# Edge attributes as two fp16 parts, turned by TensorE instead of by the DMA engines

### What is the reference?

```python
def _egnn_conv(x, src, dst, edge_attr, W_msg, W_edge, W_root, b):
    msg = x[src] @ W_msg + edge_attr @ W_edge
    agg = jax.ops.segment_max(msg, dst, num_segments=x.shape[0])
    agg = jnp.where(jnp.isneginf(agg), 0.0, agg)
    return agg + x @ W_root + b
...
c1 = jax.nn.leaky_relu(_egnn_conv(X, src, dst, edge_attr, W1_msg, W1_edge, W1_root, b1))
c2 = jax.nn.leaky_relu(_egnn_conv(c1, src, dst, edge_attr, W2_msg, W2_edge, W2_root, b2))
```

### Which lines change?

- Attributes are scaled by a power of two (`edge_scales`) and cut into two fp16 parts. Four groups of 32 columns hold the first part twice and the rest twice; against them stands one weight tile of 128 rows, two groups with the first part of the weights and two with their rest. So one matmul with 128 rows replaces two with 96.
- VectorE makes the rest in one operation (two before); ScalarE makes both copies of the first part in one operation, and copies the rest.
- TensorE turns the 8 rows of a unit three ahead, at the head of its step, into PSUM; ScalarE copies them from there straight into the tile that the matmul reads, and stores them for the second layer, which loads them with a plain DMA. The first layer no longer stores untransposed parts, nor loads attributes.
- The scale needs a bound of the attributes: ScalarE sums their magnitudes during the build (49 chunks of 128x1024, 512 KB each, loaded for this).
- The node table is cut in four pieces (6, 10, 16 and 17 tiles) where it was two, and the first tile of a product waits for each piece where it needs it.
- In the build, three of the eight paired comparisons of 128x768 for a tile are made as two of 128x384.

```diff
@@ -52,6 +52,7 @@
 BLOCK = 32
 BLOCKS = HALF // BLOCK
 PAIR = 2
+SPLIT_PAIRS = (1, 4, 6)
 
...
@@ -195,7 +200,7 @@
                                 kind="Internal").ap() for ph in range(PHASES)]
-        perm_d = nc.dram_tensor("sorted_attr_scratch", (LINES * UNIT, P), BF16, kind="Internal").ap()
...
@@ -291,9 +298,9 @@
 
         hot = carve(P, [2, CT, UNIT], F16)
         lines = carve(P, [UR, 2, UNIT], BF16)
-        attr_t = carve(P, [UR, UNIT], BF16)
+        attr_t = carve(P, [UR, UNIT], F16)
         found = carve(P, [2, 2 * 4, D])
-        cut_rest = carve(P, [2, 8, DE])
+        ident_h = carve(P, [P], F16)
         assert used[0] <= RING * ABLK // 2
...
@@ -414,6 +424,7 @@
+        attr_banks = [psX[:, b * QUAD:(b + 1) * QUAD].bitcast(F16).rearrange("q (r p) -> q r p", p=P) for b in range(2)]
...
@@ -550,6 +566,7 @@
         NODE_HALVES = [(0, SPLIT), (SPLIT, NT)]
+        CUTS = [(0, 6), (6, 16), (16, 32), (32, NT)]
...
@@ -715,10 +749,11 @@
                              raw_d[ph][bass.ds(at, UNIT), DE:DE + 2].rearrange("(p r) c -> p r c", p=P)[:, 0:1, :]
                              ).then_inc(c_raw[m], 16)
 
-            def load_unit(v, m):
-
-                sp.dma_start_transpose(attr_t[:, m, :].unsqueeze(1), perm_d[bass.ds(v * UNIT, UNIT), :]
-                                       ).then_inc(c_unit[m], 16)
+            def load_unit(v, m, i):
+
+                if i == 1:
+                    sp.dma_start(attr_t[:, m, :], attr_d[bass.ds(v, 1), :, :].rearrange("a q e -> q (a e)")
+                                 ).then_inc(c_unit[m], 16)
                 sp.dma_start(lines[:, m, :, :].rearrange("p k e -> p (k e)"),
                              lines_d[bass.ds(v, 1), :, :].rearrange("a k e -> (a k e)").partition_broadcast(P)
...
@@ -1022,16 +1059,18 @@
                 nc.tensor.transpose(psT[0:1, 0:P], peak[:, :], ident[:, :]).then_inc(s_peakt, 1)
                 pe.wait_ge(s_peak, 2 * k + 2)
                 nc.tensor.matmul(psM[:, 0:2], ones[0:1, :], powers[:, :], start=True, stop=True).then_inc(s_peakt, 1)
-                pe.wait_ge(s_rest, 2 * (k + 1))
 
             def product(k):
 
                 spread_scales(k)
+                first_tiles = [t0 for t0, _ in CUTS]
 
                 def tile(i, r, landed):
                     pe.wait_ge(s_at[r], landed)
                     pe.wait_ge(s_dev, i * RING + (NT * k + r + 1))
                     for t in range(NT):
+                        if r == 0 and t in first_tiles:
+                            pe.wait_ge(s_rest, len(CUTS) * k + first_tiles.index(t) + 1)
                         last = nc.tensor.matmul(psF[r % 2][:, 0:PARTS * D], adj[:, r, t, :],
                                                 parts[:, t, :, :].rearrange("p s d -> p (s d)"),
...
@@ -1120,11 +1166,11 @@
                     if u0 >= 2:
                         pe.wait_ge(c_scan, u * 2 + (slots + h - 3))
                     if h == 0:
-                        pe.wait_ge(c_unit[m], k_ * 32 + 32 * (53 * i + 1))
+                        if i == 0:
+                            pe.wait_ge(c_attr, u + 1)
+                        pe.wait_ge(c_unit[m], unit_count(i, k_))
                     cols = slice(h * QUAD, (h + 1) * QUAD)
-                    for part in range(PARTS):
-                        nc.tensor.matmul(bank[0:D, :], edge_w[:, part, :], attr_t[0:3 * DE, m, cols],
-                                         start=(part == 0), stop=False)
+                    nc.tensor.matmul(bank[0:D, :], edge_w[:, 0, :], attr_t[:, m, cols], start=True, stop=False)
                     if h == 0:
                         pe.wait_ge(c_hot, u + ((UNITS + 1) * i + 1))
...
@@ -1142,13 +1188,29 @@
                                                    ident[0:D, 0:D])
                     last.then_inc(c_back, 1)
 
+                def turn_attr(v, v0, m):
+                    split = split_by[phase_of(v0)][0]
+                    pe.wait_ge(c_copied, v + 1)
+                    if v0 >= 2:
+                        pe.wait_ge(c_attr, v - 1)
+                    for r in range(8):
+                        last = nc.tensor.transpose(attr_banks[v0 % 2][:, r, :], split[:, m, r, :], ident_h)
+                    last.then_inc(c_turned, 1)
+
                 def step(u, u0, m, k_, gs, at, n):
+                    if i == 0:
+                        turn_attr(u + 3, u0 + 3, (m + 3) % UR)
                     for h in range(2):
                         messages(u, u0, m, k_, gs[h], h)
                         if u0 >= 1:
                             turn(u * 2 + (h - 2), h)
 
+                if i == 0:
+                    for v in range(3):
+                        turn_attr(v, v, v)
                 all_units(pe, step)
+                if i == 0:
+                    turn_attr(UNITS + 3, UNITS + 3, (UNITS + 3) % UR)
                 turn(2 * UNITS - 2, 0)
...
@@ -1245,7 +1307,7 @@
 
                 table = H if k == 2 else V
                 act.wait_ge(s_scales, k + 1)
-                for t0, t1 in NODE_HALVES:
+                for t0, t1 in CUTS:
                     nc.scalar.activation(parts[:, t0:t1, 0, :], table[:, t0:t1, :], ACT.Copy, scale=scales[:, 0:1]
                                          ).then_inc(s_cut, 1)
...
@@ -1258,6 +1320,10 @@
                         act.wait_ge(s_win, d * WPT + (j + 5))
                         nc.scalar.copy(built[:, buf, :, j * W:(j + 1) * W],
                                        banks[j % 4][:, 0:NT * W].rearrange("p (t w) -> p t w", w=W)).then_inc(s_wev, 1)
+                        if j == WPT // 2:
+                            act.wait_ge(e_at[buf], turn * 16 + 16)
+                            nc.scalar.activation(attr_chunk[buf], attr_chunk[buf], ACT.Abs,
+                                                 accum_out=attr_sums[:, bass.ds(d, 1)]).then_inc(e_summed, 1)
                     act.wait_ge(s_wev, d * WPT + (WPT + 4))
                     act.dma_start(adj_tile(d), built[:, buf, :, :].rearrange("p t c -> p (t c)")
...
@@ -1295,38 +1361,52 @@
                 def first_part(v, v0, m, landed):
                     split, raw = split_by[phase_of(v0)][0], raw_by[phase_of(v0)][m]
                     act.wait_ge(c_raw[m], landed)
-                    nc.scalar.copy(split[:, m, :, 0:DE], raw[:, 1:9, 0:DE].bitcast(F32)).then_inc(c_top, 1)
-
-                def second_part(v, v0, m):
+                    nc.scalar.activation(split[:, m, :, :].rearrange("p r (a c) -> p r a c", a=2)[:, :, :, 0:DE],
+                                         raw[:, 1:9, 0:DE].bitcast(F32).unsqueeze(2).to_broadcast([P, 8, 2, DE]),
+                                         ACT.Copy, scale=edge_scales[:, 0:1]).then_inc(c_top, 1)
+
+                def copy_rest(v, v0, m):
                     split = split_by[phase_of(v0)][0]
-                    act.wait_ge(c_r1, v + 1)
-                    nc.scalar.copy(split[:, m, :, DE:2 * DE], cut_rest[:, m % 2, :, :]).then_inc(c_mid, 1)
-
-                def store_split(v, v0, m):
-                    split, line_parts = split_by[phase_of(v0)][0:2]
                     act.wait_ge(c_split, v + 1)
-                    act.wait_ge(c_own, v + 1)
-                    act.dma_start(perm_d[bass.ds(v * UNIT, UNIT), :].rearrange("(p r) c -> p (r c)", p=P),
-                                  split[:, m, :, :].rearrange("p r c -> p (r c)")).then_inc(c_put[m], 16)
+                    nc.scalar.copy(split[:, m, :, 3 * DE:P], split[:, m, :, DE:2 * DE]).then_inc(c_copied, 1)
+
+                def store_lines(v, v0, m):
+                    line_parts = split_by[phase_of(v0)][1]
+                    act.wait_ge(c_split, v + 1)
                     act.dma_start(lines_d[bass.ds(v, 1), :, :].rearrange("a k (p r) -> p (a k) r", p=P),
                                   line_parts[:, m, :, :]).then_inc(c_put[m], 16)
 
+                def keep_turned(v, v0, m, kept):
+                    act.wait_ge(c_turned, v + 1)
+                    if v0 >= UR:
+                        act.wait_ge(c_fwd, v * 2 - 6)
+                        act.wait_ge(c_kept[m], kept)
+                    nc.scalar.copy(attr_t[:, m, :].rearrange("q (p r) -> q p r", r=8), attr_banks[v0 % 2].rearrange("q r p -> q p r")
+                                   ).then_inc(c_attr, 1)
+                    act.wait_ge(c_attr, v + 1)
+                    act.dma_start(attr_d[bass.ds(v, 1), :, :].rearrange("a q e -> q (a e)"), attr_t[:, m, :]
+                                  ).then_inc(c_kept[m], 16)
+
                 if i == 0:
+                    act.wait_ge(c_ready, 1)
                     for v in range(7):
                         if v >= UR:
-                            act.wait_ge(c_put[v % UR], 32)
+                            act.wait_ge(c_put[v % UR], 16)
+                            act.wait_ge(c_turned, v - UR + 1)
                         first_part(v, v, v % UR, 32 * (v // UR + 1))
-                        if v >= 1:
```

(122 more changed lines are left out.)

52 lines of the change are left out of this document (32 added, 20 removed).

### What did one profiled run look like?

One profiled execution on the slowest core, in us unless ns is written; L12 is line 12 of the kernel. 1 busy time (PEld: TensorE's weight loads), 2 busy tenths in 40 slices (PEclk: granted clock), 3 DMA queues, 4 the chain that ended last, 5 costly groups with the idle time before them and its releaser, 6 DMA issues. The chain is left out here.

```text
span 5114.3 us, 107306 instructions
## 1 busy us (share of the span) xinstructions
PE 4150.0 (81%) x30285; PEld 2904.9 (57%) x30285; DVE 3780.1 (74%) x9043; ACT 1151.3 (23%) x2456; POOL 3337.9 (65%) x2989
## 2 busy tenths in 40 slices
PE   6678888479986949896678888788885899989996
PEld 1244444279886949796544455455554566656663
DVE  6599999942564265656468888788885688978987
ACT  0244555310100031111322222222222211111111
POOL 0588888877777777778766445544544366666666
PEclk8699999789898969898699999899997899999998
DMA  4233343359896918795499999999995799999997
GB/s 120 78 125 120 123 134 119 136 226 392 328 381 258 393 39 366 298 369 243 118 248 266 269 276 276 252 276 278 275 279 145 167 269 265 267 233 276 262 261 199
DMA packets 1053516, 1202.47 MB, mean 235 GB/s; under 512 B 743652, under 2 KB 905060, under 8 KB 1015273
## 3 DMA queue, kind: packets, MB, share of 16 engines
q1 hardware_dynamic: 732508, 771.60, 51.6%
q10 hardware_dynamic: 224532, 309.74, 17.8%
q0 software_dynamic: 96256, 118.68, 9.5%
HBM read 746.66 MB, written 341.75 MB: 213 GB/s over the span
## 5 line engine op out<-in xcount | busy, mean ns | idle before, releaser
L817 POOL DMA_INDIRECT sorted_edges_scratch<-staging,picks x1568 | 1881.6, 1200 | 506.8 <-issue 458.1
L1035 PE MATMUL psF<-region 128*128 128x192 f16 x12005 | 1003.6, 247 | 41.5 <-DVE region L1842 41.0
L1035 PEld LDWEIGHTS psF<-region 128*128 128x128 f16 x12005 | 999.2, 98 | 45.2 <-issue 43.3
L887 POOL DMA_INDIRECT H<-group_scan_scratch,ends_u x600 | 642.2, 1070 | 497.4 <-DMA group_scan_scratch<-region 264.3
L887 POOL DMA_INDIRECT V<-group_scan_scratch,ends_u x600 | 652.7, 1088 | 464.4 <-issue 236.9
L1133 PE MATMUL psF<-region 128*96 128x512 f16 x3288 | 812.7, 391 | 130.4 <-DVE region L1934 129.2
L1934 DVE TENSOR_SCALAR region<-region,part_tiles 128x1024 f16<-128x1024 f16 x1650 | 736.5, 486 | 202.8 <-DMA region<-sorted_lines_scratch 200.7
L1334 ACT COPY region<-psB 128x384 f32<-128x384 f32 x836 | 398.8, 477 | 1347.3 <-PE psB L1141 1176.8
L1133 PEld LDWEIGHTS psF<-region 128*96 128x96 f16 x3288 | 406.6, 126 | 478.6 <-DVE region L1934 175.5
L1582 DVE TENSOR_SCALAR region<-region 128x392 f16<-128x392 f16 x2352 | 585.6, 322 | 0.0
L1945 DVE TENSOR_TENSOR_SCAN yT<-region,yT,psF 96x512 f32<-96x512 bf16 x420 | 534.2, 1272 | 62.0 <-PE psF L1133 46.6
(11 more groups left out here) (327 smaller groups left out, 4545.4 us busy)
## 6 DMA issues: line engine op xcount, KB each, us to landing
region<-adjacency_scratch SPq DMA_DIRECT2D x245, 1568.0 KB
region<-sorted_lines_scratch SPq DMA_DIRECT2D x424, 512.0 KB
group_scan_scratch<-region ACTq DMA_DIRECT2D x836, 192.0 KB
adjacency_scratch<-region ACTq DMA_DIRECT2D x49, 1568.0 KB
sorted_attr_scratch<-staging ACTq DMA_DIRECT2D x110, 256.0 KB
staging<-in_edge_rows POOLq DMA_DIRECT2D x56, 476.0 KB
sorted_attr_scratch<-Z ACTq DMA_DIRECT2D x104, 256.0 KB
sorted_edges_scratch<-staging,picks POOLq DMA_INDIRECT x1568
```

The costliest lines, as they stand in the source:

```text
L817: nc.gpsimd.indirect_dma_start(raw_d[ph], bass.IndirectOffsetOnAxis(ap=picks[:, b, r:r + 1], axis=0), staging[:, b, r, :], None).then_inc( ...
L887: nc.gpsimd.indirect_dma_start(to[:, ph * HELD + n, :], None, found_d[g], bass.IndirectOffsetOnAxis(ap=ends_u[:, ends_at(g, n):ends_at(g, ...
L1035: last = nc.tensor.matmul(psF[r % 2][:, 0:PARTS * D], adj[:, r, t, :], parts[:, t, :, :].rearrange("p s d -> p (s d)"), start=(t == 0), st ...
```

### How fast was the old version?

| what | value |
|---|---|
| median of 3 runs | 5,110.24 us (5,107.8 to 5,126.52) |
| the profiled execution: its time, its span | 5,116.15 us, 5,114.3 us |
| mean granted TensorE clock | 0.904 |
| TensorE matmul busy | 4,150.0 us, 81% |
| VectorE busy | 3,780.1 us, 74% |
| GpSimd busy | 3,337.9 us, 65% |
| ScalarE busy | 1,151.3 us, 23% |
| DMA moved | 1,202.47 MB, 1,053,516 packets |

### What was expected?

The prediction took TensorE to set the second convolution, waits for loads through DRAM to slow the first, and VectorE to bound the build. 5,110 - 60 - 145 - 28 + 17 gave about 4,894, said as 4,880 us, range 4,800 to 4,985.

### What happened to the run time?

Change in run time: -5.1%.

The changed kernel takes 4,856.03 us, the median of 9 runs (4,845.51 to 4,864.15), beside 5,111.65 us before (10 runs). The ratio is 0.949, with a 95% interval of 0.9461 to 0.9519. The profiled execution has a span of 4,851.1 us, 263.2 us less than before.

The account below looks back on a forecast made before the run.

Parts of the forecast that it names:

- the last 14 us: Whole kernel: the terms summed to about 4,894 us; 4,880 was said because the idle time may fall further.
- First convolution, forecast 145 us: First edge convolution: 1,171 + 27 + 110 is about 1,310 us, with TensorE's idle time falling from 282 to about 110.
- The turns: First convolution, TensorE: eight turns a unit at an estimated 0.07 us each, about 115 us added.
- the attribute matmuls: Both convolutions, TensorE: one matmul of 0.38 us for two of 0.59, 0.21 us less per slot, 88 us each.
- Second convolution, forecast 60 us: Second edge convolution: TensorE loses 88 us of work, VectorE has 136 us of room, overlap is imperfect; 60 us gained.
- Products, forecast 28 us: Five products: TensorE waited 41.0 us for both halves of the cut; four parts let it start early, 28 us gained.
- Costs, forecast 17 us: VectorE-bound build: 147 more comparisons at 0.06 us add 9 us; extra scale and filling of the turned pipeline some 8.
- The way to the other side: ScalarE's in-order queue, waiting for line stores, stalls TensorE a microsecond or more per turn: about 5,170 us; slower 0.04.

### Why was the prediction right, and where its terms were off?

The forecast was 4,880 us, from 4,800 to 4,985; measured were 4,856.03 us. The direction and the place were right, two terms were mis-sized in opposite directions. That the total came within 24 us is in part luck: the two convolutions gained 74 us more than counted and the costs were 29 us higher, and the last 14 us came from a guess that the idle time might fall further.

**Main cause of the measured gain.** 205.5 of 263.2 us come from the first edge convolution, because a unit no longer waits for the load of its own freshly stored attributes. VectorE's wait for a unit's loads, which are the attributes and, behind them in the queue, the lines, fell from 200.7 to 40.6 us and the time of a unit from 6.42 to 5.58 us. With only that load cut from 256 to 16 KB, and no longer transposing, in the kernel before, and the store and every wait kept, a unit took 5.74 us: 0.68 of the 0.84 us, or 142 us over 209 units. This is read from a stretch of 600 us in one execution, behind a gather that came 460.2 us late; the time of that whole kernel, 0.9906 of before (0.9773 to 1.0038), does not confirm it. Such a stretch can be read: behind a gather 325.5 us late, in the changed kernel without its loads and sums in the build, a unit took 5.56 us, as it does without the delay. The other 0.16 us may come from VectorE's one operation less a unit; no run separates that. The rival that the mere amount of bytes did it fell for the changed kernel: 256 KB a unit loaded into a spare tile, which nothing reads, cost 0.05 us a unit. For the kernel before it was not tested in this way. The rival that TensorE had too much to do there fell too: with one attribute matmul less the convolution took 1,464.2 us instead of 1,451.0.

**First convolution, forecast 145 us, measured 205.5.** The step was right that TensorE's idle time would fall, from 282 to about 110 us (124 measured). What failed was its busy time: I counted 1,198 us, 27 more than before, and it was 1,121 us. The turns were sized well, 0.62 us a unit against 0.56, and the attribute matmuls lost 97 us against 88. But the 4,956 matmuls of the convolution that the change leaves as they were add up to 994.8 us by their rows, where they took 1,043.2 us before: TensorE was granted 0.96 of the full 2.4 GHz in the mean of the convolution instead of 0.92, and idled 124 us instead of 282. I carried the old busy time, which held slow stretches, over to a kernel without them. Some 35 us of the difference stay open, as rows overlap and do not add up to the busy time. I also named the round trip through DRAM and the transposing form of the load as one thing. The form alone, replaced by a plain load of the same bytes, is worth 0.23 us a unit.

**Second convolution, forecast 60 us, measured 73.8.** I had said that TensorE's matmuls set it, and they do: one attribute matmul less, alone, gave 66 us of the 88 us of removed work. VectorE, busy 955 of 1,063 us in the changed kernel, overlaps better than I allowed for.

**Products, forecast 28 us, measured 22.0 us within them and 7.8 us on the way to the first.** TensorE's wait for the cut table fell from 41.0 to 13.5 us. The products took 1,299.8 to 1,309.0 us in four traces with two pieces and 1,284.6 to 1,294.2 us in five with four, a mean of 15 us less, so part of the 22.0 is chance.

**Costs, forecast 17 us, measured 57 us in the build, less 11 us behind the products.** This step failed most. I priced 147 more comparisons at 0.06 us and held the loads and sums of the attributes for free. The build took 776.0 us before and 832.9 us changed; with the comparisons whole again it still took 836.6 us, with loads and sums gone too 772.3 us. So the loads and sums cost about 64 us by themselves, give or take the 14 us by which one build varies between traces, and the comparisons, beside them, nothing that shows. How the loads delay the keys (VectorE waited 91.9 us for them with whole comparisons, 45.0 before) was read from the trace, not tested by itself. The 8 us that I had put down for the extra scale and the filling of the turned pipeline did not show: the stretch from the last product matmul to the first message became 11.1 us shorter.

What I missed altogether is that most of this loss is free. With both additions undone the build was 61 us shorter and the kernel took 4,849.02 us, 7 us less, the same by the intervals. GpSimd's scatter then ended 98 us after the first message, where it had ended ahead of it, and VectorE waited 53.7 us for one gather behind it, where its longest was 12.6.

**The way to the other side**, a ScalarE queue that waits for the stores of the lines and so stalls TensorE by a microsecond or more at each turn, did not come: TensorE sat 70.9 us idle before the turns for ScalarE's copies, in total, 52.2 of them in the convolution. But the mechanism is real, and the place of one store keeps it small. With the store of the lines put back to the end of ScalarE's step, its wait for landed lines rose from 45.0 to 199.6 us, TensorE's idle time before the turns from 52.2 to 138.6 us, and the convolution by 77.3 us.

Open is why storing the attributes half a step earlier gave the kernel before nothing. The DMA share from 3,100 to 3,700 us was 1.13 there, and 0.94 with a plain load, so I hold that the transposing load filled the engines and that the lead counts only when they are free. Both changes in one kernel would show it, and that wasn't run.

### What carries over to other kernels?

Where data is stored and loaded again within a pipeline, ask for each transfer whether a unit waits for it: here 240 KB less on a waited-for load gave 0.68 us a unit (with 0.23 us of it for a plain in place of a transposing load), and 256 KB more off the path cost 0.05. Products of bytes and time that fit a bandwidth limit are no proof of one; a load of the same size that nobody waits for is a cheap test. Where an engine works in order, ask what stands behind each of its waits: a store issued half a step later cost 77.3 us here. Before paying for a shorter stage, look at what runs beside it to a later deadline, as the scatter did here.

### What did the runs show of the hardware?

- A comparison of 128x384 fp16 took 585 ns in the median where one of 128x768 took 550: half the elements, no less time. The halves have runs of 3 elements where the whole has runs of 6; why they are no faster is open.
- GpSimd's scatters lengthened beside VectorE's comparisons. From 300 to 900 us in the kernel before, where VectorE ran groups of six comparisons of 1.47 us in all every 1.86 us, 172 of 308 scatters took 1.45 to 1.65 us and 75 took up to 1.2 us; in the changed kernel, where some groups are of three, 55 of 372 and 254. The shortest take 0.97 us. The Trainium skill, SBUF — State Buffer, Who interferes with whom, says that a `tensor_scalar` in a two-port mode can hold the port pair that GpSimd needs for the whole instruction. The trace fits this, though the page speaks of one instruction and the scatter lasts about as long as six in a row, 1.55 us. The groups are not all of it: with whole groups, but with the loads of attributes, it was 113 of 356 and 191.
- The DMA moved 309 GB/s at a share of 1.01 in a stretch of many small and broadcast transfers in which it had moved 265 without the added load, at nearly the same step (5.63 and 5.58 us); its share of 0.92 had looked close to full.
- A transposing load of 256 KB kept the queue that issued it for 1.19 us in the median, a plain load of the same bytes for 0.33 us. The packets under 512 bytes of the whole kernel fell from 743,652 to 302,692 with the plain form.
